# A decoder layer whose recurrence makes gate times state in full precision on GpSimd instead of VectorE

## The edit

GpSimd makes the float32 product of gate and state, both halves in one instruction; VectorE keeps the float16 product and the remainder and now waits for GpSimd's product. The layer norm roots come after the product of the third step of every four. ScalarE, before it overwrites gates, waits for both products.

```diff
+            def full_product(n, q):
+
+                if n == 0 and q == 0:
+                    pl.wait_ge(V("gates_ready"), 1)
+                    pl.wait_ge(V("state_zero"), 1)
+                wait(pl, V("state_ready"), n * 16 + q)
+                pl.tensor_tensor(u[:, q % 2], gnow[:, :, q % 8, :], state_of((q - 1) % 16), ALU.mult)\
+                  .then_inc(V("u_full"), 1)
+
             for n in range(S // 16):
-                for c in range(4):
-                    if 4 * n + c >= 3:
-                        rstd3(n, c - 3)
+                for q in range(16):
+                    full_product(n, q)
+                    c = 4 * n + q // 4 - 3
+                    if q % 4 == 2 and c >= 0:
+                        rstd3(c // 4, c % 4)
...
-                wait(act, V("u_full"), n * 32 + (8 * i - 8))
+                wait(act, V("u_full"), n * 16 + (4 * i - 4))
+                wait(act, V("u_high"), n * 16 + (4 * i - 4))
...
                     dve.tensor_tensor(uh[:, j], g, last, ALU.mult).then_inc(V("u_high"), 1)
+                    dve.wait_ge(V("u_high"), n * 16 + (q + 1))
+                    dve.wait_ge(V("u_full"), n * 16 + (q + 1))
                     for k in range(KD):
-                        dve.tensor_tensor(u[:, j, k], g[:, k], last[:, k], ALU.mult).then_inc(V("u_full"), 1)
-                    for k in range(KD):
-                        dve.wait_ge(V("u_full"), halves[k])
                         dve.tensor_tensor(ul[:, j, k], u[:, j, k], uh[:, j, k], ALU.subtract).then_inc(V("u_low"), 1)
```

More of the change, by code:

```diff
@@ L1073, in step16 @@
                     last = state_of((q - 1) % 16)
-                    summed, *halves = (v if isinstance(n, int) else dve.compute_val(v)
-                                       for v in (n * 16 + q, n * 32 + (2 * q + 1), n * 32 + (2 * q + 2)))
+                    summed = n * 16 + q
                     if isinstance(n, int) and n == 0 and q == 0:
```

## The program it belongs to

```python
def step(carry, xs):
    r, state = carry
    ...
    inp = retained @ Wi.T + bi
    gate = jax.nn.sigmoid(inp @ Wg.T + bg)
    blended = gate * state + (1.0 - gate) * inp
    state = jnp.tanh(blended @ A.T + inp @ Bm.T)
    out = state @ Wo.T + bo
    return ((r, state), out)
```

## Where the time went without the edit

| | before |
|---|---|
| time, median of 3 runs | 1304.35 us (1303.56 to 1306.31) |
| the profiled execution's own time, its span | 1304.31 us, 1302.5 us |
| PE busy | 1166.6 us (90%) |
| DVE busy | 959.6 us (74%) |
| ACT busy | 650.8 us (50%) |
| POOL busy | 315.4 us (24%) |
| two uh products in a row start at | 1101.70 and 1102.97 us |
| mean granted TensorE clock, 1060 to 1120 us | 0.95 of full speed |

### Its profile

The page is one execution under the profiler, slowest core; times in us unless marked ns, Lnnn a source line. Parts: engine busy times, 40 slices in busy tenths (PEclk is TensorE's granted clock), DMA queues, the critical chain, the costliest instruction groups (busy, mean ns, idle before and its releaser), DMA issues.

```text
span 1302.5 us, 32452 instructions
## 1 busy us (share of the span) xinstructions
PE 1166.6 (90%) x12281; PEld 878.9 (67%) x12281; DVE 959.6 (74%) x3147; ACT 650.8 (50%) x1481; POOL 315.4 (24%) x492
## 2 busy tenths in 40 slices
PE   2667999999999999999999999988688888888888
PEld 1434777777777777777777777666577676767778
DVE  2756778877777787788777777734688888888878
ACT  1234565565666566656655665563233333333346
POOL 1102222232323223222323232212011111111161
PEclk7878999999999999999999999999799999999979
DMA  7355446544654565465456545210211111121115
GB/s 131 54 85 86 91 90 101 110 88 98 103 111 78 106 103 103 90 102 115 82 100 104 106 82 96 56 49 33 66 56 55 51 55 55 51 58 52 49 60 203
DMA packets 152385, 109.51 MB, mean 84 GB/s; under 512 B 15015, under 2 KB 148135, under 8 KB 152231
## 3 DMA queue, kind: packets, MB, share of 16 engines
q1 hardware_dynamic: 150240, 107.33, 40.6%
q10 hardware_dynamic: 1990, 0.12, 0.1%
HBM read 69.39 MB, written 37.75 MB: 82 GB/s over the span
## 4 chain that ended last, share of the span: by engine, by line
PE 71%; DVE 15%; issue 5%; DMA 4%; ACT 4%; SPq 1%; POOL 1%; DVEq 0%; POOLq 0%; ACTq 0%
PE bank L508 13%; PE bank L682 11%; PE bank L522 9%; PE bank L633 8%; PE bank L544 7%; PE bank L556 7%; PE bank L603 4%; DVE uh L1082 4%; PE bank L500 4%; ACT xres L738 3%; DMA pool<-q_parts 3%; DVE mx L964 2%; DVE ln L1058 2%; DVE rT L978 2%; PE bank L651 1%
## 5 line engine op out<-in xcount | busy, mean ns | idle before, releaser
L964 DVE TENSOR_REDUCE mx<-bank 128x2 f32<-128x512 f32 x512 | 346.9, 684 | 200.6 <-PE bank L556 199.6
L738 ACT ACTIVATE pool<-bank 128x512 f32<-128x512 f32 x512 | 298.9, 599 | 312.2 <-PE bank L544 310.4
L556 PE MATMUL bank<-kb,pool 96*128 96x256 bf16 x1024 | 200.6, 278 | 42.3 <-DMA pool<-q_parts 29.4
L544 PE MATMUL bank<-pool,kb 97*128 97x512 bf16 x512 | 195.5, 384 | 1.7 <-ACT pool L738 1.6
L556 PEld LDWEIGHTS bank<-kb,pool 96*128 96x128 bf16 x1024 | 98.7, 99 | 136.1 <-DMA pool<-q_parts 31.9
L682 PE MATMUL bank<-uh,Apart 128*128 128x32 f16 x3072 | 120.4, 179 | 51.3 <-DVE uh L1082 46.5
L738 ACT ACTIVATE xres<-bank 128x64 f32<-128x64 f32 x256 | 57.1, 223 | 217.6 <-PE bank L682 217.6
L682 PEld LDWEIGHTS bank<-uh,Apart 128*128 128x128 bf16 x3072 | 95.8, 97 | 99.7 <-DVE uh L1082 99.3
L522 PE MATMUL bank<-pool,vst 128*32 128x256 f32 x2048 | 126.3, 388 | 0.7 <-ACT pool L738 0.7
L304 POOL TENSOR_SCALAR ln<-ln 128x2 f32<-128x2 f32 x64 | 14.1, 220 | 465.3 <-DVE ln L924 465.3
L651 PE MATMUL bank<-WoT,xhat 128*128 128x128 f32 x512 | 122.2, 326 | 0.0
(11 more groups left out here) (129 smaller groups left out, 2158.5 us busy)
## 6 DMA issues: line engine op xcount, KB each, us to landing
pool<-q_parts SPq DMA_DIRECT2D x192, 128.0 KB, 5.0
q_parts<-qpart SPq DMA_DIRECT2D x32, 384.0 KB, 2.8
xin<-in_x_dram SPq DMA_DIRECT2D x32, 256.0 KB, 6.6
xres<-in_x_dram SPq DMA_DIRECT2D x32, 256.0 KB, 3.0
cin<-in_ctx_dram SPq DMA_DIRECT2D x32, 256.0 KB, 3.3
x_rows<-xres SPq DMA_DIRECT2D x32, 256.0 KB, 2.2
drive_rows<-drive SPq DMA_DIRECT2D x32, 256.0 KB, 2.1
cin<-drive_rows SPq DMA_DIRECT2D x64, 128.0 KB, 2.1
```

Of the source, the lines that this page charges most:

```text
L544: pe.matmul(sbank[step % 2][:, :], kb[0:MROW + 1, r, kt * P:(kt + 1) * P], qx[0:MROW + 1, r, h:h + 2, :], start=True, stop=True).then_inc( ...
L556: ins = pe.matmul(mbank[step % 2][:, e * S:(e + 1) * S], qx[0:MROW, r, h + e, m * P:(m + 1) * P], kb[0:MROW, r, :], start=True, stop=True)
L738: act.activation(dst, src, func, **kw).then_inc(V(signal), 1)
L964: dve.tensor_reduce(mx[:, s.ring(MAXES, 2), H * m + h:H * m + h + 2], mbank[step % 2][:, :].rearrange("p (e q) -> p e q", e=2), AX_X, ALU. ...
```

## Expected

The prediction took a serial recurrence of 256 steps (tanh, uh, uh and ul matmuls) as the bound. A later ul, less slack, adds some 0.17 us a step, 43 us, plus 1 to 4 us for roots: 1348 us, range 1318 to 1378.

## Measured

The edit cost 3.2% of the run time.

| | before | after |
|---|---|---|
| time, median of 4 runs each | 1305.33 us (1303.56 to 1307.82) | 1346.29 us (1344.89 to 1347.74) |
| ratio after / before, 95% interval | | 1.0318 (1.0305 to 1.0331) |
| first to last uh product | 914.8 to 1243.8 us: 329.0 us | 916.5 to 1286.8 us: 370.3 us |
| mean granted TensorE clock in that stretch | 0.93 | 0.73 |

The changed kernel is 41.0 us slower, and the recurrence alone grew by 370.3 - 329.0 = 41.3 us. The two profiled executions differ by 1345.9 - 1302.5 = 43.4 us, so nearly all of the loss is in the 256 steps; over 255 distances from step to step it is 0.162 us a step. The other 2 us lie mostly ahead of the recurrence, where the first uh product starts at 916.5 instead of 914.8 us; in these kernels that start varies from 912.7 to 916.8 us, and not with the total.

What follows compares the result with a forecast made beforehand.

Steps and rivals of the forecast that it cites:

- At best nothing on the path gets shorter.: In the recurrence: taking the two u instructions off VectorE leaves tanh, uh and the matmuls as they are.
- GpSimd's product, estimated at 0.45 us: Per step, GpSimd's 128x64 product: 1.57 ns an element over a fixed 353 ns, about 0.45 us.
- The way to a faster kernel that the prediction named: GpSimd's product under 0.25 us hides behind the uh matmuls, VectorE's steps lighten: 1301 us; chance of faster 0.03.
- GpSimd's start, put at 0.05 to 0.1 us after uh: Per step, GpSimd's product starts 0.05 to 0.1 us after uh could, as its wait passes another engine.
- The hand-over from GpSimd to ul: Per step, between GpSimd's product and VectorE's remainder: ul follows the product 0.06 us behind.
- The slack ahead of the ul matmuls: Per step before the change: ul's first half is ready some 0.05 us before TensorE wants it.
- The roots, put at 1 to 4 us: Every fourth step, the layer norm root behind GpSimd's product makes the next product late, 1 to 4 us in all.
- The lower TensorE clock: Opposite risk, in the recurrence: TensorE, idle more of each step, is granted the lower clock for longer; no size given.
- The small delay behind the layer norm's moments: On VectorE: lighter steps take this delay away, part of the faster case ending at 1301 us; chance of faster 0.03.

## Afterwards

### Why the prediction was right

It forecast 1348 us, range 1318 to 1378, slower at 0.92; the kernel took 1346.29 us against 1305.33 us, ratio 1.0318 (1.0305 to 1.0331). Direction, mechanism and total held; several terms of the sum were mis-sized and cancelled, so it is in part luck that the total came within 2 us. GpSimd's product and the delay by the layer norm's roots were put too long, the hand-over too short, and slack was counted that wasn't there; some 5 of the 41 us come from the lower clock and from late steps, which the sum had at nothing.

**The main cause.** In each of 256 serial steps the remainder ul now has to wait for a product on GpSimd that takes 358 ns, and then for a hand-over of 0.10 us. ul starts 0.51 us after uh instead of 0.36 us, and since the ul matmuls had no slack, the step goes from 1.27 to 1.41 us at full clock: 255 x 0.14 = 36 of the 41 us. The rest is in part the lower TensorE clock and in part seven late steps, both below. Three runs show the cause. With one more product on VectorE between uh and u, and none on GpSimd, ul started 0.50 us after uh and the kernel took 1343.42 us. With only half the product on GpSimd (292 ns; the second half's remainder was taken from the first half's product) it took 1331.83 us, 14.5 us less than the changed kernel. With the full product on GpSimd, but unused and started only after the remainders, it took 1306.23 us, ratio 1.0000 (0.9990 to 1.0009).

**"At best nothing on the path gets shorter."** Right. VectorE's work fell by 34.4 us, which is 0.13 us a step and not the 0.2 us that the prediction put, but uh, tanh and the 20 matmuls bound the step before and still take what they took at full clock. The product u ran beside the uh matmuls: the remainder made from it was ready just when they ended, and the ul matmuls followed them without a gap.

**GpSimd's product, estimated at 0.45 us: too long by 0.09 us.** It took 358 ns. The estimate drew a line through 128x256 (756 ns) and 128x512 (1159 ns), of different instructions, and read 353 ns of fixed cost at its left end. Between 32 and 64 elements the same instruction took 292 and 358 ns: 2.06 ns an element over some 226 ns. Carried on to 256 elements this gives 754 ns, beside the 756 ns of that row, an addition; it is the 128x512 instruction, a subtraction with 1159 ns, that lies below it (1282 ns). As far as these rows show, the misfit came from a line through two different instructions, not from the small shape. The way to a faster kernel that the prediction named, a product under 0.25 us, was out of reach even for half the elements (292 ns).

**GpSimd's start, put at 0.05 to 0.1 us after uh.** It was 0.04 to 0.05 us, the lower end. The prediction worked this term out from no row.

**The hand-over from GpSimd to ul, put at 0.06 us: too short by 0.04 us.** From the product's end to ul's start it is 0.10 us in nearly all steps; the chain shows VectorE's queue step over the wait and then issue.

**The slack ahead of the ul matmuls, put at 0.05 us: there was none.** The prediction compared the end of ul's first half with the start of the matmul. But the signal takes that long: from ul's start to the ul matmuls it was 0.25 us before, 0.19 us for the first half and 0.06 us for the signal, and 0.25 us again in the changed kernel, where TensorE plainly waits for it. ul was on the path already, or within 0.01 us of it, though the chain of waits did not show it. The extra product on VectorE made ul 0.14 us later and the step 0.14 us longer. In the kernel with GpSimd's product behind the remainders, even a ul that was 0.01, 0.02 or 0.03 us late made its step 0.01, 0.02 or 0.03 us longer.

**The roots, put at 1 to 4 us: nothing measurable.** The estimate made them run past the next state. The next product starts 0.05 us after uh after a root as elsewhere, since GpSimd was idle for 0.21 to 0.28 us between the root and that product in nearly all steps; with products and roots on GpSimd, but out of the way of ul, the ratio was 1.0000.

**The lower TensorE clock, named only as a risk.** It came true: 0.73 in the recurrence against 0.93. It is a consequence and a small one. With five matmuls that nobody reads put into TensorE's wait, the clock was 0.97 and the kernel took 1344.24 us, 2 us less (3 us, each counted from its own kernel before). From the distances between steps (mean 1.445 us against 1.41 us at full clock; 1.281 against 1.27 us before) it is at most 6 us, and some 2.5 us of that are seven steps of 1.77 to 1.80 us, in which ul started 0.45 us behind the product instead of 0.10 us. They are the same seven steps, at two places that recur every 64 steps, in all four kernels in which ul waits for GpSimd, and in none of the others; what held VectorE up there is open.

**The small delay behind the layer norm's moments, which lighter steps on VectorE were to take away.** They did take it away, but there was little to gain: before, two steps of the 256 had a uh that started 0.24 to 0.25 us after the end of tanh instead of 0.04 us, 0.4 us in all.

**Contention between VectorE and GpSimd, not in the prediction.** With uh made from one input instead of two, GpSimd's product took 330 ns instead of 358 and the kernel 1341.79 us: that is 4.5 us of the 41, or 5.9 us when each is counted from its own kernel before. That the two engines read at the same time is the likely reason; but this uh was also 0.03 us shorter, and no run separates the two. The Trainium skill (GPSIMD Engine Reference, Key points) names this contention for VectorE instructions with two SBUF inputs, and the traces agree: with VectorE making u itself and a GpSimd product beside it that nobody read, VectorE's two u instructions took 0.43 us together instead of 0.29 us, and the kernel took 1344.95 us though u did not come from GpSimd. The same section calls VectorE about twice as fast for elementwise work; here one 128x64 product took VectorE 225 ns and GpSimd 358 ns, or 330 ns beside a one-input uh, 1.6 and 1.5 times as long.

Not tried: a single wait ahead of ul, which might take some of the 0.10 us of the hand-over back. ul reads uh as well as u, so it needs both waits.

### What to carry to other kernels

In a serial recurrence, ask for each engine's instruction when its consumer needs it, signal time included, before its work is moved to an idle engine: busy time saved on VectorE (34 us here) is worth nothing when the moved piece comes back later than it did. To read slack, compare start to start in a step where the consumer surely waits, not the producer's end with the consumer's start. An idle GpSimd is not a free one: its products cost time to VectorE's two-input instructions beside them (0.15 us a step where GpSimd's product ran beside VectorE's two u instructions), and none that could be measured when they ran behind the remainders.

### What the runs showed of the hardware that was not expected

- GpSimd's float32 product with two inputs took 292 ns for 128x32 and 358 ns for 128x64 beside a two-input uh, and 321 ns for 128x64 when it started 0.11 us after uh instead of 0.05 us.
- Two VectorE products of 128x32 took 0.43 to 0.44 us together instead of 0.29 us beside a GpSimd product that started 0.03 us ahead of them, a delay of 0.15 us, where 0.29 us of that product's record were still to come. VectorE's uh, which started ahead of GpSimd, kept its 225 ns.
- TensorE's mean granted clock fell from 0.95 to 0.73 with waits of about 0.15 us a step between its uh and ul matmuls, and stood at 0.97 when these were filled with five matmuls a step. At the half clock a step took 1.45 us instead of 1.41 us.
- The hand-over from GpSimd to VectorE took 0.10 us, but 0.45 us in the same seven steps of all four kernels in which ul waited for GpSimd; why is open.
